# A graph attention layer with residual and layer norm: transfers of 128 partitions, normalisation on ScalarE, and eight PSUM banks for the block sums

**Profile.** One profiled execution on the slowest core, in us unless ns is written; L12 is line 12 of the kernel. 1 busy time (PEld: TensorE's weight loads), 2 busy tenths in 40 slices (PEclk: granted clock), 3 DMA queues, 4 the chain that ended last, 5 costly groups with the idle time before them and its releaser, 6 DMA issues.

```text
span 1910.7 us, 24260 instructions
## 1 busy us (share of the span) xinstructions
PE 1090.3 (57%) x6835; PEld 969.9 (51%) x6837; DVE 1207.1 (63%) x2720; ACT 538.7 (28%) x1871; POOL 971.6 (51%) x813
## 2 busy tenths in 40 slices
PE   2567654555567555566677665264555565565654
PEld 1446432334457555566676664254544465564644
DVE  4755664666437444555666555166767777888988
ACT  1342332332001101111111111032445445555555
POOL 4388888888888888200000000665555554554552
PEclk9999999999999777777888777688888877778787
DMA  5799999997665555433333333566778777877773
GB/s 141 190 256 294 267 278 270 273 279 238 215 199 164 190 184 189 165 145 144 147 147 147 145 145 101 164 179 185 210 211 230 217 217 230 227 220 216 230 237 108
DMA packets 335799, 381.94 MB, mean 200 GB/s; under 512 B 49476, under 2 KB 262941, under 8 KB 335576
## 3 DMA queue, kind: packets, MB, share of 16 engines
q1 hardware_dynamic: 140685, 163.47, 27.5%
q10 hardware_dynamic: 148384, 144.24, 25.8%
q0 software_dynamic: 46608, 72.69, 13.8%
HBM read 257.00 MB, written 122.88 MB: 199 GB/s over the span
## 4 chain that ended last, share of the span: by engine, by line
DMA 55%; PE 15%; DVE 12%; issue 7%; ACT 5%; SPq 3%; ACTq 2%; POOL 1%; DVEq 0%; POOLq 0%
DMA areaB<-xs_rows 24%; DMA out_dram<-areaB 20%; DMA areaA<-local_rows 8%; PE ps L679 5%; PE ps L740 4%; PE ps L804 3%; ACT areaB L930 3%; DVE areaB L1190 2%; PE ps L580 2%; DVE areaA L1168 1%; DVE areaB L1378 1%; ACTq L894 1%; ACT areaB L829 1%; DVE areaB L1352 1%; DMA type_rows<-type_b 1%
## 5 line engine op out<-in xcount | busy, mean ns | idle before, releaser
L509 POOL DMA_INDIRECT areaB<-in_x_dram,src_idx x400 | 537.0, 1343 | 123.3 <-issue 121.2
L804 PE MATMUL ps<-areaC,areaA 128*128 x2368 | 381.4, 329 | 290.2 <-ACT ps L810 178.4
L804 PEld LDWEIGHTS ps<-areaC,areaA 128*128 128x128 f32 x2368 | 353.7, 237 | 317.9 <-issue 317.7
L569 POOL TENSOR_TENSOR areaA<-areaD,wS 128x1024 f32<-128x1024 fp8e4 x148 | 281.1, 1900 | 310.3 <-PE ps L804 306.2
L1269 DVE SCALAR_TENSOR_TENSOR areaB<-codeb,ps 128x375 f32<-128x375 bf16 (+1 forms) x402 | 194.1, 539 | 249.6 <-PE ps L580 247.1
L740 PE MATMUL ps<-WV,areaB 128*125 128x129 f32 x2400 | 339.8, 303 | 9.8 <-DVE areaB L1269 9.2
L740 PEld LDWEIGHTS ps<-WV,areaB 128*125 128x125 f32 x2400 | 329.5, 218 | 11.5 <-DVE areaB L1269 10.3
L679 PE MATMUL ps<-T,areaA 128*125 x1181 | 179.7, 261 | 189.0 <-DVE areaA L1168 130.5
L679 PEld LDWEIGHTS ps<-T,areaA 128*125 128x125 bf16 x1181 | 174.4, 180 | 207.4 <-issue 204.4
L509 POOL DMA_INDIRECT areaA<-w_rows,b_idx x10 | 9.5, 953 | 421.5 <-DMA w_rows<-areaD 418.8
L930 ACT ACTIVATE areaB<-areaB,nbias,rstd 128x128 f32<-128x128 f32 x490 | 202.6, 480 | 32.3 <-DVE nbias L1372 31.6
(11 more groups left out here) (209 smaller groups left out, 877.7 us busy)
## 6 DMA issues: line engine op xcount, KB each, us to landing
areaB<-in_x_dram SPq DMA_DIRECT2D x97, 512.0 KB, 6.6
out_dram<-areaB ACTq DMA_DIRECT2D x48, 1024.0 KB, 10.7
areaA<-local_rows SPq DMA_DIRECT2D x37, 1000.0 KB
areaC<-y_rows SPq DMA_DIRECT2D x50, 500.0 KB
xs_rows<-areaB POOLq DMA_DIRECT2D x66, 375.0 KB, 7.2
areaB<-xs_rows SPq DMA_DIRECT2D x66, 375.0 KB
y_rows<-areaB ACTq DMA_DIRECT2D x66, 375.0 KB
hot_rows<-areaC SPq DMA_DIRECT2D x37, 500.0 KB
```

What stands on the lines that cost most here:

```text
L509: pool.indirect_dma_start(out=into, out_offset=None, in_=table, in_offset=bass.IndirectOffsetOnAxis(ap=idx[:, j:j + 1], axis=0)).then_inc( ...
L569: pool.tensor_tensor(M[:, s % MR:s % MR + CHUNK, :], hotN[:, c % HR, at:at + CHUNK * P].rearrange("p (s n) -> p s n", n=P), wS[:, s:s + CH ...
L804: mm(ps[:, bass.ds(at[u], P)], lhsT=M[:, (s0 + u) % MR, :], rhs=y_flat[:, bass.ds(at[CHUNK + u], P)], start=False, stop=True, skip_group_c ...
```

**Timings so far.**

| | before |
|---|---|
| median of three runs | 1918.73 us (1909.25 to 1928.6) |
| profiled execution, its own time | 1912.54 us |
| span of its profile | 1910.7 us |
| TensorE, VectorE, ScalarE, GpSimd busy | 57%, 63%, 28%, 51% |
| chain of waits: `xs_rows` loads, `out` stores, `local_rows` loads | 24%, 20%, 8% |

**Task.**

```python
def gat_conv(x, edge_index, edge_attr, W, a_src, a_dst, We, a_edge, b):
    src, dst = (edge_index[0], edge_index[1])
    n = x.shape[0]
    xs = x @ W
    al_s = xs @ a_src
    al_d = xs @ a_dst
    al_e = edge_attr @ We @ a_edge
    a = al_s[src] + al_d[dst] + al_e
    a = jnp.where(a > 0, a, 0.2 * a)
    m = jax.ops.segment_max(a, dst, num_segments=n)
    e = jnp.exp(a - m[dst])
    s = jax.ops.segment_sum(e, dst, num_segments=n)
    w = e / (s[dst] + 1e-16)
    out = jax.ops.segment_sum(w[:, None] * xs[src], dst, num_segments=n)
    return out + x + b
...
out = jnp.where(is_var, ov, jnp.where(is_red, orr, oi))
return jax.nn.relu(out)
...
x = _layernorm(x + gnn(x, ...), axis=-1)
```

**Change tried.** The intermediate tensors in DRAM and the SBUF tiles that face them get 128 rows in place of 125. The bias rows are put into the spare rows of the `yb` buffers and travel through `y_rows`; the types of first steps go into rows 125 to 127 of `hot_rows`, so `first_rows` and its separate loads fall away. ScalarE normalises all 16 blocks of a round, in shares of six, five and five; VectorE normalises none. The block sums use all eight PSUM banks, and ScalarE presets seven groups ahead in place of three. The loading of edge attributes and what hangs on it move three iterations later.

```diff
@@ -70,7 +70,7 @@
-    XG = 24
+    XG = 27
     walk_at = {}
@@ -86,11 +86,10 @@
     local_rows = nc.dram_tensor("local_rows", (PAD_STEPS, EP), bf16).ap()
-    first_rows = nc.dram_tensor("first_rows", (T, PAD_STEPS, P), f8).ap()
     code_rows = nc.dram_tensor("code_rows", (TILES, EP), bf16).ap()
-    xs_rows = nc.dram_tensor("xs_rows", (EP, TILES, C), fp32).ap()
-    y_rows = nc.dram_tensor("y_rows", (EP, TILES, C), fp32).ap()
-    hot_rows = nc.dram_tensor("hot_rows", (EP, RUN, P), f8).ap()
+    xs_rows = nc.dram_tensor("xs_rows", (P, TILES, C), fp32).ap()
+    y_rows = nc.dram_tensor("y_rows", (P, TILES, C), fp32).ap()
+    hot_rows = nc.dram_tensor("hot_rows", (P, PAD_STEPS, P), f8).ap()
     w_rows = nc.dram_tensor("w_rows", (TILES, EP), fp32).ap()
@@ -136,7 +135,7 @@
         dL = sb("dL", [LANES, LE], i32)
-        src_idx = sb("src_idx", [EP, TILES], i32)
+        src_idx = sb("src_idx", [P, TILES], i32)
         d4f = sb("d4f", [LANES, Q])
@@ -154,7 +153,7 @@
         type_b = sb("type_b", [TP, TL * P], bf16)
-        dlocT = sb("dlocT", [EP, PAD_STEPS])
+        dlocT = sb("dlocT", [P, PAD_STEPS])
         wS = sb("wS", [P, PAD_STEPS])
@@ -186,14 +185,14 @@
         xD = areaB[:, 0:ND * 8 * P].rearrange("p (k j c) -> p k j c", k=ND, j=8)
-        xs = areaB[0:EP, 0:XS * PAIR * C].rearrange("p (k n) -> p k n", k=XS)
+        xs = areaB[:, 0:XS * PAIR * C].rearrange("p (k n) -> p k n", k=XS)
         xm = areaB[:, 3072:3072 + 2 * T * G * EP].rearrange("p (a t n) -> p a t n", a=2, t=T)
-        yb = areaB[0:EP, 5376:5376 + YB * PAIR * C].rearrange("p (k j c) -> p k j c", k=YB, j=PAIR)
-        xg = areaB[0:EP, 8192:8192 + 4 * PAIR * C].rearrange("p (k j c) -> p k j c", k=4, j=PAIR)
+        yb = areaB[:, 5376:5376 + YB * PAIR * C].rearrange("p (k j c) -> p k j c", k=YB, j=PAIR)
+        xg = areaB[:, 8192:8192 + 4 * PAIR * C].rearrange("p (k j c) -> p k j c", k=4, j=PAIR)
         xz = areaB[:, :].rearrange("p (k j c) -> p k j c", k=XZ, j=16)
...
         areaC = sb("areaC", [P, 4 * YC * P + HB * 1024])
-        hotb = areaC[0:EP, 4 * YC * P:].bitcast(f8).rearrange("p (k n) -> p k n", k=HB)
+        hotb = areaC[:, 4 * YC * P:].bitcast(f8).rearrange("p (k n) -> p k n", k=HB)
         X_sum = areaC[0:EP, 0:TILES * 4]
@@ -394,7 +392,7 @@
                     sp.dma_start(local_rows.rearrange("(i p) n -> p i n", p=P), dl_b[:, :, :]).then_inc(s_localrows, 16)
-                if g == 28:
+                if g == 31:
                     sp.wait_ge(v_tab, 1)
@@ -404,11 +402,6 @@
                     loaded += 1
-                if g == 60:
-                    sp.wait_ge(v_first, T)
-                    for t in range(T):
-                        sp.dma_start(first_rows[t].rearrange("(i p) n -> p i n", p=P), first_s[t])\
-                            .then_inc(s_firstrows, 16)
@@ -434,6 +427,11 @@
+            for t in range(T):
+                sp.dma_start(yb[EP + t:EP + t + 1, :, :, :].rearrange("a k j c -> a (k j) c"),
+                             convs[t][5].rearrange("(a r c) -> a r c", a=1, r=1).to_broadcast([1, YB * PAIR, C]))\
+                    .then_inc(s_bias, 16)
             for c in range(XS):
@@ -442,10 +440,6 @@
                          lane_cols(7)[:, 0:LE // 2].bitcast(bf16)).then_inc(s_coderows, 16)
-            for t in range(T):
-                sp.dma_start(ysb[EP + t:EP + t + 1, :, :, :].rearrange("a k j c -> a (k j) c"),
-                             convs[t][5].rearrange("(a r c) -> a r c", a=1, r=1).to_broadcast([1, 4 * YC, C]))\
-                    .then_inc(s_bias, 16)
             for c in range(PAIRS):
@@ -454,6 +448,11 @@
+            sp.wait_ge(v_first, T)
+            for k in range(HB):
+                sp.wait_ge(s_hot[k], 16 * ((X_CHUNKS - k + HB - 1) // HB))
+            for t in range(T):
+                sp.dma_start(hot_rows[EP + t].rearrange("(i p) n -> p i n", p=P), first_s[t]).then_inc(s_firstrows, 16)
             sp.dma_start(tabN, tabs[SB:KINDS * SB, :].rearrange("(a k i) s -> a k (i s)", a=1, k=4)).then_inc(s_tabn_in, 16)
@@ -462,7 +461,7 @@
                 n = min(YC, TILES - YC * j)
-                sp.dma_start(ysb[0:EP, j % 4, 0:n, :], y_rows[:, YC * j:YC * j + n, :]).then_inc(s_yl[j % 4], 16)
+                sp.dma_start(ysb[:, j % 4, 0:n, :], y_rows[:, YC * j:YC * j + n, :]).then_inc(s_yl[j % 4], 16)
@@ -483,6 +482,8 @@
             pool.memset(beside[:, :], -1).then_inc(s_pad, 1)
+            pool.memset(src_idx[:, :], 0).then_inc(s_pad, 1)
+            pool.memset(dlocT[:, :], -1.0).then_inc(s_pad, 1)
             pool.memset(ident[:, :], 0.0).then_inc(s_const, 1)
@@ -543,14 +544,10 @@
                 k = c % HR
-                pool.dma_start(hotN[0:EP, k, :], hot_rows[:, c * HC:(c + 1) * HC, :].rearrange("p s n -> p (s n)"))\
+                pool.dma_start(hotN[:, k, :], hot_rows[:, c * HC:(c + 1) * HC, :].rearrange("p s n -> p (s n)"))\
                     .then_inc(s_hotn[k], 16)
-                pool.dma_start(hotN[EP:P, k, :], first_rows[:, c * HC:(c + 1) * HC, :].rearrange("t s n -> t (s n)"))\
-                    .then_inc(s_hotn[k], 16)
...
             pool.wait_ge(s_firstrows, 16 * T)
-            for k in range(HB):
-                pool.wait_ge(s_hot[k], 16 * ((X_CHUNKS - k + HB - 1) // HB))
             pool.wait_ge(s_wrows, 16)
@@ -562,7 +559,7 @@
                 if i % 2 == 0:
-                    pool.wait_ge(s_hotn[c % HR], 32 * (c // HR + 1))
+                    pool.wait_ge(s_hotn[c % HR], 16 * (c // HR + 1))
                 if s >= MR:
@@ -632,7 +629,7 @@
                     pe.wait_ge(s_attr, 16)
-                    pe.wait_ge(s_pad, 3)
+                    pe.wait_ge(s_pad, 5)
                 if j < 16:
@@ -695,14 +692,14 @@
                         .then_inc(p_vsel, 1)
-                if g < 17:
-                    attr_step(g)
-                if g == 18:
+                if 3 <= g < 20:
+                    attr_step(g - 3)
+                if g == 21:
                     pe.wait_ge(v_tabF, 1)
...
                     transpose(bank(6)[0:KINDS * SB + 2, 0:P], tabF[:, :], P).then_inc(p_tab, 1)
-                if g in (18, 19, 20):
-                    steps_transposed(g - 18)
+                if g in (21, 22, 23):
+                    steps_transposed(g - 21)
                 if g == XG:
@@ -728,7 +725,7 @@
                     at = ((h % 2) * G + k) * C
-                    last = transpose(bank(h % 2)[:, k * EP:(k + 1) * EP], xs[:, c % XS, at:at + C], EP)
+                    last = transpose(bank(h % 2)[:, k * EP:(k + 1) * EP], xs[0:EP, c % XS, at:at + C], EP)
                 last.then_inc(p_xT, 1)
@@ -781,8 +778,12 @@
+            pe.wait_ge(a_wS, 3)
+            for k in range(4):
+                last = mm(bank(k), lhsT=zeros_b[:, 0:P], rhs=zeros_b[:, :], start=True, stop=True)
+            last.then_inc(p_bank, 1)
             pe.wait_ge(s_tabn_in, 16)
-            pe.wait_ge(s_bias, 16 * T)
             y_flat = ysb[:, :, :, :].rearrange("p k j c -> p (k j c)")
@@ -814,7 +815,6 @@
                     act.dma_start(col[:, t:t + 1], a.rearrange("(c a) -> c a", a=1)).then_inc(s_par, 16)
-            act.dma_start(attr[:, 0:LE * ED], edge_attr.rearrange("(p j) d -> p (j d)", j=LE)).then_inc(s_attr, 16)
@@ -823,28 +823,31 @@
+            act.dma_start(attr[:, 0:LE * ED], edge_attr.rearrange("(p j) d -> p (j d)", j=LE)).then_inc(s_attr, 16)
             for g in range(NODE8):
...
                 last.then_inc(a_red, 1)
-                if g < 16:
-                    j = g
+                if 3 <= g < 19:
+                    j = g - 3
                     act.wait_ge(p_attrT, j + 1)
...
                     copy(attrT[:, j % 2, :], bank(4 + j % 2)[:, 0:4 * LANES]).then_inc(a_attrT, 1)
-                if g in (5, 9, 13, 17):
-                    k = (g - 5) // 4
+                if g in (8, 12, 16, 20):
+                    k = (g - 8) // 4
                     act.wait_ge(p_attr, 4 * (k + 1))
...
                         .then_inc(a_attr, 1)
-                if g in (19, 20, 21):
-                    k = g - 19
+                if g in (22, 23, 24):
+                    k = g - 22
                     act.wait_ge(p_dl, k + 1)
+                    act.wait_ge(s_pad, 4)
                     n = 512 if k < 2 else 256
-                    copy(dlocT[:, 512 * k:512 * k + n], bank(4 + k % 2)[0:EP, 0:n]).then_inc(a_dl, 1)
+                    copy(dlocT[0:EP, 512 * k:512 * k + n], bank(4 + k % 2)[0:EP, 0:n]).then_inc(a_dl, 1)
                 if g == 50:
@@ -865,6 +868,7 @@
+            act.wait_ge(s_bias, 16 * T)
             act.wait_ge(s_coderows, 16)
@@ -875,7 +879,7 @@
                 copy(als[:, h * G:h * G + n], got[:, :, C])
-                copy(yb[:, c % YB, (h % 2) * G:(h % 2) * G + n, :], got[:, :, 0:C]).then_inc(a_y, 1)
+                copy(yb[0:EP, c % YB, (h % 2) * G:(h % 2) * G + n, :], got[:, :, 0:C]).then_inc(a_y, 1)
                 if h % 2 == 1 or h == GROUPS - 1:
@@ -899,7 +903,6 @@
```

(45 more changed lines are left out.)

**Predicted.** Transfers of 125 partitions, spread over few of the 16 DMA engines, were taken to bound the kernel; 1919 less 180 (edge stage), 80 (block stage) and 10 (node stage) gave 1649, so 1650 us, range 1550 to 1760 us.

**Effect.** Change in run time: -19.1%.

The kernel after takes 1549.9 us (median of four runs, 1544.79 to 1555.17), beside 1913.99 us for the kernel before on the same chip (four runs too). The ratio is 0.8088, with a 95% interval of 0.8033 to 0.8143: faster by 19%. The profiled execution has a span of 1548.0 us, 362.7 us less than before.

A forecast was written before the change was run, and what follows sets the result against it.

The forecast's parts named there:

- the edge stage's term: Edge stage, about 590 to 1160 us: VectorE sets the pace, about 390 us in place of 570, a gain of 180 us.
- that of the node stage: Node stage, at a DMA share of 0.94: a gain of about 10 us.
- Main cause: Edge stage: 125-partition transfers use few DMA engines and saturate SyncE's queue; 128 partitions use all 16, so the limit lifts.
- the feared case: Whole kernel: spread unchanged, TensorE at low clock, 4.9 us a group, about 2045 us; slower by over 1% had chance 0.04.
- Block stage: 1220 to 1900 us: store landing falls from 11 to about 8 us, 49 rounds near 12 us, gain about 80 us.
- ScalarE's longer share: Block stage: ScalarE's last share grows from three blocks to five, 0.8 us; in the slow case it adds 41 us.

**Why the prediction was right about the cause and wrong about the size.**

The prediction was 1650 us, with a range of 1550 to 1760; the kernel takes 1549.9 us, just below it. The direction was right, and the gain, 364 us, was forecast as 269. The step that failed is the size of the edge stage's term (180 us forecast, 242 measured), and after it that of the node stage (10 and 36).

**Main cause: right.** It was said that transfers of 125 partitions use few of the 16 DMA engines and that this held SyncE's queue and the edge stage. The cause of the measured time is this: a transfer of 125 rows is spread over few of the DMA engines, and one of 128 rows over all. With only the row counts changed the kernel took 1576.7 us, 17.9% less than the kernel before beside it; the whole change brought 19.1%. What shows the spread to be the reason is a kernel that moved the same 125 rows as 112 and 13, in twice the transfers: 1601.9 us when all direct transfers were cut so, 1727.3 us when only SyncE's loads of `xs_rows` and stores of `hot_rows` were.

The traces record the start and end of every DMA packet, and show the number. From 830 to 1100 us of the kernel before, exactly five packets were under way in 66% of the time and fewer than five in under 0.1%; the mean was 6.2, the share of 0.39 of 16 engines. Without the packets of the code loads (1500 bytes each) there were at most six in 99% of the time and never more than eight. In the kernel after, from 700 to 850 us, 16 or more were under way in 36% of the time and 11.4 in the mean; in the kernel with all direct transfers cut, in 50%, and 14.7. (A record does not name its engine.) The Trainium skill, page "DMA: Bandwidth & Descriptors", section "Why a DMA increments its semaphore by 16 and not by 1", states that a transfer is cut over the largest number of engines, at most 16, that divides its slowest dimension on both sides; by that rule 125 rows get 5, 112 get 16 and 13 get 13. The five packets of the old edge stage and the two kernels with cut transfers agree with it.

**Edge stage: the term that was mis-sized.** The prediction took 390 us in place of 570 for the stage, a gain of 180; from first product to the end of the softmax the gain was 242 us. Products took 338 us (557.4 to 895.1), in place of 579. Three things were off. A group was priced at 2.7 us, the sum of VectorE's two operations by their rows; after, groups start every 2.50 us (706.71 and 709.21), and 134 times 0.2 us is 27 us. The records of the two operations overlap: one starts at 706.71 and takes 1.22 us, the next starts at 707.84. The rows of the kernel before showed the same (960.10 with 1.22 us, then 961.23). Then 30 us were allowed for gathers that still run; they ended sooner (the last issue came at 673 us in place of 777, with a median of 945 ns for the last ones in place of 1205) and VectorE was busy for 230.0 of the 230 us from 600 to 830. And the stage had been longer than taken: 579 us, not 570.

**Clock: the feared case did not come.** The strongest case against the forecast had TensorE at the low clock, with 18 products at 4.08 us, throughout (its sum was given as 2045 us; the terms named, 1919, 87 and 41, make 2047). In the old stage TensorE stood idle for about 5 us whenever it waited for `xs_rows`, ran its first group at the low clock (4.08 us) and later ones at the high one (2.16 us); the granted clock was 0.80 there. Without the waits it was 1.00 from 600 to 830 us and 18 products took 2.26 us.

**Node stage: mis-sized.** It was given 10 us and gained 36, and with the rows alone the first product comes at 559.4 us in place of 593.6, so this too is their doing. An even spread of the direct transfers is not all of it. These are the stretches from 150 to 300 us (busy us and number of instructions of TensorE, its weight loads, VectorE, ScalarE and GpSimd; clock, DMA share, GB/s) of the kernel before, of the one after, and of the one with all direct transfers cut to 112 and 13 and gathers of 125 rows:

```profile
150.00:300.00 150.00, 91.38 (x459) 63.38 (x459) 91.69 (x164) 42.18 (x264) 122.93 (x105) 1.00 1.01 279
```

```profile
150.00:300.00 150.00, 98.19 (x514) 71.50 (x514) 91.67 (x161) 42.18 (x264) 118.91 (x120) 1.00 0.96 301
```

```profile
150.00:300.00 150.00, 90.57 (x455) 62.68 (x455) 91.15 (x163) 42.20 (x264) 124.17 (x111) 1.00 0.98 274
```

The cut transfers move no more there than the kernel before, 274 and 279 GB/s; only with 128 rows, gathers included, is it 301. The last load of nodes starts at 432 us before, at 431 us with the cut transfers and at 418 us after. Still, the first product comes at 572.4 us with them, so 21 of the 36 us need no 128 rows, and the rest came with them; which transfer brings which part was not isolated.

**Block stage: right size, partly wrong reason.** A gain of 80 us was forecast and 85 us came. The mechanism that was named, ScalarE held at each load until the store of a round has landed, is what the traces show: 140.7 us of such waits before, 2.6 us after, landing 10.7 and 6.2 us (8 was forecast). Also right was that eight banks don't lift this wait: with ScalarE's normalising and the banks but transfers of 125 rows, the kernel took 1915.2 us and still waited 114.9 us for stores. ScalarE's longer share, held for a loss of 0.8 us a round, cost nothing that shows there (707 us for the stage, 709 before).

What was missed comes after the wait is gone. VectorE's relief and the banks were given nothing. But with short landings VectorE holds the round: with the rows alone ScalarE's waits for stores fell from 140.7 to 7.2 us, its presets' waits for VectorE's ReLU rose from 72.2 to 163.1 us, and the stage gained only 56 of the 85 us. The other 29 came with the normalising and the banks together. With VectorE normalising six of 16 again it is 89% busy from 1000 to 1500 us (72% without) and the kernel takes 1568.9 us; with four banks again it takes 1568.1 us.

**What to carry to other kernels.**

Look at the row count of every large transfer before its size: when a stage waits for loads while the mean DMA share is low, find the largest number up to 16 that divides the row count and compare the share with that number over 16 (here 0.39 beside 5/16, with the code loads on top), and cut the transfer (112 and 13) or fill it to 128 rows; here the three rows more cost nothing that the traces show. When one kind of transfer is mended, the next one with the same fault can take its place: with only `xs_rows` loads and `hot_rows` stores cut, the `y_rows` stores held the kernel (13% of its chain), so mend all. Parts of a change that show nothing alone (0.3% here) may pay once the wait that hid them is gone (27 us here), so try them again then.

**What the runs showed of the hardware.**

An issue in SyncE's queue is no fixed cost. In the kernel before, the same `hot_rows` store of 125 rows held the queue for 0.25 us at 612.97 us and for 5.70 us at 951.85 us, with one and the same instruction; in the kernel after, the 37 stores hold it for 0.32 us each. The likeliest reading, argued and not shown by a row, is a queue that has filled because the transfers ahead drain slowly.

```profile
612.97 0.25 SPq L415 DMA_DIRECT2D hot_rows<-areaC  x1
```

A gather's issue on GpSimd was longer with 125 rows, 1343 ns on average, than with 128, 1077 ns; the packets of GpSimd's queue fell from 46608 to 25040.

```profile
L509 POOL DMA_INDIRECT areaB<-in_x_dram,src_idx x400 | 537.0, 1343 | 123.3 <-issue 121.2
```

```profile
L510 POOL DMA_INDIRECT areaB<-in_x_dram,src_idx x400 | 430.9, 1077 | 121.9 <-issue 121.5
```

With all direct transfers cut in two and gathers of 125 rows it was 1533 ns. Why it rises there, and how much of the node stage's gain of 36 us belongs to the gathers, was not isolated.
